# Five last node blocks handled as a set at the end of a graph network's third pass

## Chip, cores and metric

The kernel runs on one core of one Trainium2 chip. The metric is the device time of one execution in microseconds; the median of several executions is compared. Profiled times are of one execution, counted from the start of its span.

## What is computed

Four graph layers are applied to 12500 nodes with 96 features and 200000 edges sorted by destination. Each layer takes a layer norm and a relu of x, forms messages over the edges, and adds its result to x. The change lies between the third and the fourth layer:

```python
def _L2_gnn_ref(feat, src, dst, W, b):          # third layer
    m = jax.nn.relu(feat[src]) + EPS
    ex = jnp.exp(m - seg_max[dst])
    a = ex / denom[dst]
    msg = jax.ops.segment_sum(a * m, dst, num_segments=N)
    return (feat + msg) @ W + b

x = x + _L2_gnn_ref(h, src, dst, L2_gnn_W, L2_gnn_b)
h = jnp.maximum(_layernorm(x, axis=-1), 0.0)
# fourth layer: h @ W4, two attention scores per node, edge softmax, weighted segment sum, tanh
x = x + _L3_gnn_ref(h, L3_gnn_W, L3_gnn_att_src, L3_gnn_att_dst, L3_gnn_bias, edge_index)
```

## The kernel before

Nodes lie in 98 blocks of 128 (one node per partition), edges in 1563 tiles of 128. A pass over the edges (one for each layer) runs 1664 steps in 104 iterations of 16. For each tile POOL issues an indirect DMA that gathers 128 rows of a node table in DRAM (L629); TensorE multiplies them with a one-hot matrix (L753), and VectorE adds the product to the block's sums (L1388). The gather ring of the fourth pass has 64 slots.

In the third pass the blocks are finished in an order by size, and from iteration 11 on (`WAIT`) each iteration carries a *job*: it turns the finished sums of one block into its row of the fourth pass's table. 93 of the 98 jobs run inside the loop, beside the gathers. The five that remain (`TAILN`) run after the last step. They have buffers of their own, in `gathered_rows`, and PSUM banks of their own (`job_bank`).

A job consists of these stages, tied together by three counters (`jv` for VectorE, `jp` for TensorE, `ja` for ScalarE):

- `message_rows` (VectorE): load the block's number into a register (L1429), reciprocal of the denominators (L1440), product with the numerators (L1442), sum with h (L1444). In the tail it first sets the constant ones, two memsets for each block (L1438, L1439).
- `turn` 0 and `project` 0 (TensorE, L758 and L764) with a ScalarE copy between them (L1098).
- `norm_rows` (VectorE): new x with its sum (L1452 and the accumulator's read), mean (L1454), centred rows (L1456).
- `deviation_root` (ScalarE): squares with their sum (L1103 and the accumulator's read), then the inverse root of the variance on one column: logarithm (L1105), exponential (L1107), and a Newton step in four instructions (L1108 to L1114).
- `turn` 1, ScalarE relu (L1098), `project` 1.
- `place_rows` (ScalarE): a register load of the block's number (L1117), four scaled copies out of PSUM (L1124 to L1127: the table row's features, its score, `H`, and the block's two scores), and the DMA to the table (L1129).

`with_jobs` writes out the tail stage by stage: for every stage all five blocks, one after the other, and within a stage a block's instructions stay together. Each engine works through its instructions in the order written. POOL starts the fourth pass when all 98 table DMAs have landed (`pool.wait_ge(tab_wr[L], ...)`); TensorE, ScalarE and VectorE start it when the last block is placed (`of_job(JA, "placed", ITERS, TAILN - 1)`).

Of the kernel before, what the change touches and what calls it, by code (L numbers as in the profile page):

```python
# [26 lines left out]
P = 128  # L27
# [42 lines left out]
def build(nc, z, x, src, dst, ew, eaT, w0T, b0, We, be, W1, b1, W2, b2, gamma, beta, W3, b3, W4, W4T, att, bias4, out):  # L70
    NB, SCH, SW, STEPS, ITERS, TR, DU, CH = z.NB, z.SCH, z.SW, z.STEPS, z.ITERS, z.TR, z.DU, z.CH
    ctx = ExitStack()
    with ctx:
# [350 lines left out]
        def of_job(order, name, g, i):  # L424
# [8 lines left out]
            if i is None:  # L433
                return g * total + (before + at - total * WAIT)
            return total * (ITERS - WAIT) + TAILN * before + i * len(stage) + at
# [5 lines left out]
        def with_jobs(eng, stages, load, jobs):  # L441
# [11 lines left out]
            def body(g, limit, depth):  # L453
                for j in range(RING):
                    issue(g, top + j, limit)
                    for at, late, fn in jobs:
                        if at == j and late <= depth:
                            fn(g - late if isinstance(g, int) else g + (-late), None)
# [9 lines left out]
            for at, late, fn in jobs:  # L468
                if late:
                    fn(ITERS - 1, None)  # L470
            for at, late, fn in jobs:
                for i in range(TAILN):
                    fn(ITERS + i, i)

        def job_place(i):

            return job_buffers(work[:, 8 * D:8 * D + JOB] if i is None else gathered[:, i * JOB:(i + 1) * JOB])

        def job_bank(stage, i):

            return 4 + stage if i is None else ((0, 5, 2, 7)[stage] + i) % 8
# [153 lines left out]
        def _(pe):  # L635
# [96 lines left out]
            def steps(L):  # L732
# [22 lines left out]
                def turn(which, g, i):  # L755
                    b = job_place(i)[which]
                    pe.wait_ge(jv, of_job(JV, ("input", "centred")[which], g, i))
                    pe.transpose(PS[0:D, job_bank(2 * which, i), 0:P], b, ident[:, :]).then_inc(jp, 1)  # L758

                def project(which, g, i):  # L760
                    t = job_place(i)[2 + which]
                    pe.wait_ge(ja, of_job(JA, ("copy1", "relu2")[which], g, i))
                    w = (w3, w4x)[which]
                    pe.matmul(PS[:, job_bank(2 * which + 1, i), 0:(D, D + 3)[which]], t, w[:, :], start=True, stop=True).then_inc(jp, 1)  # L764
# [14 lines left out]
                else:  # L779
                    with_jobs(pe, [(0, sum_tile)], None, [  # L780
                        (7, 0, lambda g, i: turn(0, g, i)), (10, 0, lambda g, i: project(0, g, i)),
                        (15, 0, lambda g, i: turn(1, g, i)), (1, 1, lambda g, i: project(1, g, i))])
# [116 lines left out]
            pe.wait_ge(ja, of_job(JA, "placed", ITERS, TAILN - 1))  # L899
# [4 lines left out]
        def _(act):  # L904
# [190 lines left out]
            def turned_copy(which, g, i):  # L1095
                t = job_place(i)[2 + which]
                act.wait_ge(jp, of_job(JP, ("turn1", "turn2")[which], g, i))
                act.activation(t[0:D, :], PS[0:D, job_bank(2 * which, i), 0:P], (ACT.Copy, ACT.Relu)[which]).then_inc(ja, 1)  # L1098

            def deviation_root(g, i):  # L1100
                cols = job_place(i)[5]
                act.wait_ge(jv, of_job(JV, "centred", g, i))
                act.activation(job_place(i)[0], job_place(i)[1], ACT.Square, accum_out=cols[:, 7:8]).then_inc(ja, 1)  # L1103
                act.wait_ge(ja, of_job(JA, "square", g, i))
                act.activation(cols[:, 8:9], cols[:, 7:8], ACT.Ln, bias=col[:, 5:6], scale=1.0 / D).then_inc(ja, 1)  # L1105
                act.wait_ge(ja, of_job(JA, "log", g, i))
                act.activation(cols[:, 8:9], cols[:, 8:9], ACT.Exp, scale=-0.5).then_inc(ja, 1)  # L1107
                act.activation(cols[:, 9:10], cols[:, 7:8], ACT.Identity, bias=col[:, 6:7], scale=-0.5 / D).then_inc(ja, 1)  # L1108
                act.wait_ge(ja, of_job(JA, "half", g, i))
                act.activation(cols[:, 10:11], cols[:, 8:9], ACT.Copy, scale=cols[:, 8:9]).then_inc(ja, 1)  # L1110
                act.wait_ge(ja, of_job(JA, "again", g, i))
                act.activation(cols[:, 10:11], cols[:, 10:11], ACT.Identity, bias=col[:, 7:8], scale=cols[:, 9:10]).then_inc(ja, 1)
                act.wait_ge(ja, of_job(JA, "ratio", g, i))
                act.activation(cols[:, 11:12], cols[:, 10:11], ACT.Copy, scale=cols[:, 8:9]).then_inc(ja, 1)  # L1114

            def place_rows(g, i):
                b = act.value_load(block_of_job[:, bass.DynSlice(g, 1)], min_val=0, max_val=NB - 1)  # L1117
                rows, ps = job_place(i)[4], PS[:, job_bank(3, i), :]
                act.wait_ge(jp, of_job(JP, "product2", g, i))
                if i is None:  # L1120
                    act.wait_ge(tab_wr[3], g * 16 + (16 - 16 * WAIT))
                act.wait_ge(ja, of_job(JA, "root", g, i))
                root = job_place(i)[5][:, 11:12]
# [4 lines left out]
                act.wait_ge(ja, of_job(JA, "placed", g, i))  # L1128
# [7 lines left out]
                (10, 0, lambda g, i: turned_copy(0, g, i)), (14, 0, deviation_root), (2, 1, lambda g, i: turned_copy(1, g, i)), (4, 1, place_rows)])  # L1136
# [49 lines left out]
            act.wait_ge(ja, of_job(JA, "placed", ITERS, TAILN - 1))  # L1186
# [21 lines left out]
        def _(dve):  # L1208
# [146 lines left out]
            def steps(L):  # L1355
# [59 lines left out]
                else:  # L1415
                    with_jobs(dve, [(0, one_hot), (2, add)], load_by_size, [
                        (4, 0, message_rows), (10, 0, norm_rows)])
                dve.wait_ge(added, add_base + STEPS)
# [9 lines left out]
            def message_rows(g, i):  # L1428
                dve.load(job_reg, block_of_job[:, bass.DynSlice(g, 1)])  # L1429
                b = dve.snap(job_reg, min_val=0, max_val=NB - 1)  # L1430
                e, m = A2[:, bass.DynSlice(b, 1), 0:D].rearrange("p a f -> p (a f)"), A2[:, bass.DynSlice(b, 1), D:2 * D].rearrange("p a f -> p (a f)")
                if i is None:
                    dve.wait_ge(added, g * RING + (2 * (STEPS + 1) + 1))
                else:
                    dve.wait_ge(added, 3 * (STEPS + 1))
                    if i == 0:
                        for n in range(TAILN):
                            link(dve.memset(gathered[D:D + 1, n * JOB + 2 * D:n * JOB + 2 * D + 2 * P], 1.0))  # L1438
                            link(dve.memset(job_place(n)[4][:, D:D + 1], 1.0))  # L1439
                signal(dve.reciprocal(e, e))  # L1440
                dve.wait_ge(jv, of_job(JV, "inverse", g, i))
                signal(dve.tensor_tensor(e, e, m, ALU.mult))  # L1442
                dve.wait_ge(jv, of_job(JV, "weighted", g, i))
                signal(dve.tensor_tensor(job_place(i)[0], e, one(H, b), ALU.add))  # L1444

            def norm_rows(g, i):
                if i is not None:
                    dve.load(job_reg, block_of_job[:, bass.DynSlice(g, 1)])
                b, cols = dve.snap(job_reg, min_val=0, max_val=NB - 1), job_place(i)[5]
                x = one(X, b)  # L1450
                dve.wait_ge(jp, of_job(JP, "product1", g, i))
                signal(dve.scalar_tensor_tensor(out=x, in0=x, scalar=1.0, in1=PS[:, job_bank(1, i), 0:D], op0=ALU.mult, op1=ALU.add, accum_out=cols[:, 5:6]))  # L1452
                dve.wait_ge(jv, of_job(JV, "sum", g, i))
                signal(dve.tensor_scalar(cols[:, 6:7], cols[:, 5:6], 1.0 / D, None, ALU.mult))  # L1454
                dve.wait_ge(jv, of_job(JV, "mean", g, i))
                signal(dve.tensor_scalar(job_place(i)[1], x, cols[:, 6:7], None, ALU.subtract))  # L1456
# [167 lines left out]
            link(dve.memset(job_place(None)[4][:, D:D + 1], 1.0))  # L1624
# [3 lines left out]
            dve.wait_ge(ja, of_job(JA, "placed", ITERS, TAILN - 1))  # L1628
# [161 lines left out]
```

## Time and profile before

| what | value |
|---|---|
| median of 3 executions | 8365.18 us (8362.41 to 8368.89) |
| profiled execution | 8356.49 us, its span 8354.6 us |
| POOL busy | 6000.8 us, 72% of the span |
| TensorE busy | 5559.1 us, 67% |
| VectorE busy | 5179.0 us, 62% |
| ScalarE busy | 1753.5 us, 21% |

The profile's page gives each engine's busy time, the chain of work that ended last and the costliest groups of instructions. The timeline gives start and length of each instruction, and in brackets the idle time of its engine ahead of it with what ended it. The profiled execution is 8.7 us shorter than the median of the three.

### The profile page before, as it was taken

The numbers are of one execution on the slowest core, as the hardware profiler recorded it, in microseconds if no ns is written. First come the engines' busy times: TensorE is split into PE (matmuls) and PEld (weight loads), VectorE is DVE, ScalarE is ACT, GpSimd is POOL, SyncE is SP. The second block draws the span as 40 slices with busy tenths as digits, with TensorE's granted clock in tenths as the row PEclk, the third lists the DMA queues.
The fourth block names the chain that finished last, engine by engine and source line by source line (L and its number), as shares of the span: only waits on it lengthen the run. The fifth ranks groups of instructions, "written<-read, shape, count | busy, mean of one in ns | idle before, by whom it ended". The sixth has DMA issues, their size and how long they took to land.

```text
span 8354.6 us, 181116 instructions
## 1 busy us (share of the span) xinstructions
PE 5559.1 (67%) x18689; PEld 4055.8 (49%) x18690; DVE 5179.0 (62%) x20419; ACT 1753.5 (21%) x7099; POOL 6000.8 (72%) x6306
## 2 busy tenths in 40 slices
PE   6678787787465565556736666666665777777775
PEld 4445455554344444444524555544444555555554
DVE  5555555655666666666665555555555777777777
ACT  1000000000222222222420111111113333333334
POOL 5777777777577777777437777777776777777774
PEclk7655555555555555555656666566665555555555
DMA  4433333333333333333222333333322222222222
GB/s 107 106 94 97 92 99 95 94 94 96 96 82 81 81 81 81 82 81 82 50 77 80 82 81 82 82 82 82 82 80 60 69 69 69 70 68 70 70 69 64
DMA packets 977759, 680.65 MB, mean 81 GB/s; under 512 B 749197, under 2 KB 849757, under 8 KB 977692
## 3 DMA queue, kind: packets, MB, share of 16 engines
q0 software_dynamic: 226320, 388.68, 19.2%
q10 hardware_dynamic: 579188, 256.12, 11.6%
q1 hardware_dynamic: 172184, 35.17, 2.1%
q14 instruction: 51, 0.42, 0.0%
q8 instruction: 16, 0.26, 0.0%
HBM read 564.19 MB, written 115.11 MB: 81 GB/s over the span
## 4 chain that ended last, share of the span: by engine, by line
POOL 53%; issue 26%; PE 6%; DMA 6%; DVE 4%; DVEq 2%; ACT 1%; POOLq 1%; SPq 1%; ACTq 0%
POOL gathered_rows L629 40%; POOL R L629 13%; PE PS L753 3%; DMA R<-table,staged_index 3%; DMA gathered_rows<-table,staged_index 2%; DVEq L1345 1%; DVEq L1353 1%; PE PS L741 1%; SPq L534 0%; DVE R L1440 0%; PE PS L727 0%; POOLq L627 0%; DVE work L1365 0%; PE PS L723 0%; ACT R L1197 0%
## 5 line engine op out<-in xcount | busy, mean ns | idle before, releaser
L629 POOL DMA_INDIRECT gathered_rows<-table,staged_index x4689 | 4460.2, 951 | 1694.9 <-issue 1387.2
L753 PE MATMUL PS<-gathered_rows,work 128*128 x6656 | 2106.7, 465 | 1132.9 <-DVE work L1365 536.0
L753 PEld LDWEIGHTS PS<-gathered_rows,work 128*128 128x128 f32 x6656 | 1590.2, 298 | 1910.1 <-issue 1874.4
L629 POOL DMA_INDIRECT R<-table,staged_index x1563 | 1484.2, 950 | 524.3 <-issue 451.7
L753 PE MATMUL PS<-work 128*128 128x96 f32 x3328 | 1171.4, 475 | 799.9 <-ACT work L1053 792.2
L817 PE MATMUL PS<-gathered_rows,work 128*128 128x98 f32 x3328 | 1170.8, 472 | 472.8 <-ACT gathered_rows L1182 387.4
L753 PEld LDWEIGHTS PS<-work 128*128 128x128 f32 x3328 | 834.0, 311 | 1137.5 <-ACT work L1053 1087.8
L1388 DVE TENSOR_TENSOR R<-R,PS 128x96 f32 (+1 forms) x3328 | 1012.4, 304 | 455.6 <-PE PS L753 348.6
L1365 DVE TENSOR_SCALAR work<-iota,dst_in_block 128x128 f32<-128x128 f32 x3328 | 993.5, 299 | 402.3 <-issue 392.4
L817 PEld LDWEIGHTS PS<-gathered_rows,work 128*128 128x128 f32 x3328 | 856.5, 318 | 644.8 <-ACT gathered_rows L1182 413.6
L1380 DVE TENSOR_TENSOR work<-gathered_rows,R 128x96 f32<-128x96 f32 x1664 | 434.4, 261 | 673.0 <-ACTq L980 649.1
L1388 DVE TENSOR_TENSOR X<-X,PS 128x96 f32 x1664 | 421.3, 253 | 627.3 <-PE PS L753 611.8
L1053 ACT ACTIVATE work<-work 128x96 f32<-128x96 f32 x1664 | 470.3, 283 | 1507.4 <-DVE work L1380 1428.4
L1362 DVE TENSOR_SCALAR work<-iota,dst_in_block,weight_of_step 128x128 f32<-128x128 f32 x1664 | 597.5, 360 | 179.9 <-issue 103.1
L1182 ACT ACTIVATE gathered_rows<-R,batch_columns 128x97 f32 x1664 | 609.0, 373 | 393.9 <-issue 384.6
L1721 DVE SCALAR_TENSOR_TENSOR R<-R,batch_columns,PS 128x98 f32 x1664 | 514.1, 309 | 273.7 <-PE PS L817 263.9
L741 PE MATMUL PS<-R 128*128 128x384 f32 x832 | 610.8, 835 | 28.3 <-DVEq L1470 23.6
L1710 DVE TENSOR_SCALAR work<-iota,dst_in_block 128x128 f32<-128x128 f32 x1664 | 495.1, 298 | 0.3 <-issue 0.2
L1151 ACT COPY batch_columns<-R 128x1 f32 x1664 | 297.1, 179 | 817.8 <-issue 411.3
L1648 DVE TENSOR_SCALAR work<-R,cols 128x128 bf16<-128x128 bf16 x1664 | 454.2, 274 | 22.9 <-issue 13.1
L1030 ACT COPY work<-R 128x96 f32 x98 | 26.6, 272 | 1835.2 <-issue 1438.0
L791 PE MATMUL PS<-ad_split,work 128*128 x1664 | 335.0, 202 | 58.5 <-DVE work L1648 32.2
(356 smaller groups left out, 3831.1 us busy)
## 6 DMA issues: line engine op xcount, KB each, us to landing
edge_products<-R ACTq DMA_DIRECT2D x416, 192.0 KB
R<-edge_products ACTq DMA_DIRECT2D x1664, 48.0 KB
gathered_rows<-table,staged_index POOLq DMA_INDIRECT x4689
R<-dst_rows_of_step ACTq DMA_DIRECT2D x208, 256.0 KB
R<-in_eaT ACTq DMA_DIRECT2D x416, 64.0 KB
R<-table,staged_index POOLq DMA_INDIRECT x1563
staged_index<-src_of_tile SPq DMA_DIRECT2D x588, 4.0 KB
table<-R SPq DMA_DIRECT2D x7, 1344.0 KB, 10.0
```

What stands on the lines that cost most here:

```text
L629: pool.indirect_dma_start(ering[L][:, k % SLOTS[L], 0:W], None, tab[L], bass.IndirectOffsetOnAxis(ap=ib[:, k % COLS:k % COLS + 1], axis=0) ...
L741: pe.matmul(PS[:, 4 + q % 2, 0:4 * D], eaq[:, q, :], wquad, start=True, stop=True).then_inc(ea_mm, 1)
L753: pe.matmul(PS[:, k % 4, 0:W], sel[:, k % 4, :], rhs, start=True, stop=True).then_inc(summed[L], 1)
L817: pe.matmul(PS[:, k % 4, 0:D + 2], sel[:, k % 4, :], scaled[:, k, :], start=True, stop=True).then_inc(summed[3], 1)
L1053: act.activation(msg[:, k % 4, 0:D], pre[:, k % 4, 0:D], ACT.Relu).then_inc(msg_rdy, 1)
L1182: act.activation(scaled[:, k, 0:D + 1], slot_rows(sregs[HALF:RING], k)[:, 0:D + 1], ACT.Copy, scale=pp[:, k // RING, k % RING:k % RING + 1 ...
L1362: dve.tensor_scalar(sel[:, k % 4, :], iota[:, :], dstl[:, bass.DynSlice(s, 1)], wst[:, bass.DynSlice(s, 1)], ALU.is_equal, ALU.mult).then_ ...
L1365: dve.tensor_scalar(sel[:, k % 4, :], iota[:, :], dstl[:, bass.DynSlice(s, 1)], None, ALU.is_equal).then_inc(sel_rdy, 1)
L1388: dve.tensor_tensor(ab, ab, PS[:, k % 4, 0:W], ALU.add).then_inc(added, 1)
L1648: dve.tensor_scalar(selT[:, k % 4, :], dstrows[:, k // HALF % 2, k % HALF, :], col[:, 0:1], None, ALU.is_equal).then_inc(selT_rdy, 1)
L1710: dve.tensor_scalar(sel[:, k % 4, :], iota[:, :], dstl[:, bass.DynSlice(g * SPAN + k, 1)], None, ALU.is_equal).then_inc(sel_rdy, 1)
L1721: dve.scalar_tensor_tensor(out=ab, in0=ab, scalar=facB[:, k // RING, k % RING:k % RING + 1], in1=PS[:, k % 4, 0:D + 2], op0=ALU.mult, op1= ...
```

## The change

Only the five tail blocks are handled otherwise; the loop's jobs keep their instructions. The tail is written out by itself:

- one register load of five block numbers on VectorE, and two memsets that cover all five blocks;
- each VectorE operation is issued for the five blocks in turn (five reciprocals, five products, five sums, five additions to x), and the five means are taken by one instruction;
- ScalarE issues five squares, then one logarithm and one exponential over five columns;
- the Newton step moves to VectorE, on five columns at once;
- ScalarE places only the table row (two copies and the DMA); VectorE writes `H` and the block's scores, each block after ScalarE's two copies of it;
- the three engines start the fourth pass on VectorE's counter, after its last placing.

```diff
+                    for i in TAIL:
+                        pe.wait_ge(jv, INPUT + i + 1)
+                        pe.transpose(PS[0:D, tail_bank(0, i), 0:P], tail_place[i][0], ident[:, :]).then_inc(jp, 1)
+                    for i in TAIL:
+                        pe.wait_ge(ja, COPY1 + i + 1)
+                        pe.matmul(PS[:, tail_bank(1, i), 0:D], tail_place[i][2], w3[:, :], start=True, stop=True).then_inc(jp, 1)
...
-            pe.wait_ge(ja, of_job(JA, "placed", ITERS, TAILN - 1))
+            pe.wait_ge(jv, NEWTON + 1 + 2 * TAILN)
...
+            for i in TAIL:
+                act.wait_ge(jp, TURN1 + i + 1)
+                act.copy(tail_place[i][2][0:D, :], PS[0:D, tail_bank(0, i), 0:P]).then_inc(ja, 1)
+            for i in TAIL:
+                act.wait_ge(jv, CENTRED + i + 1)
+                act.activation(tail_place[i][0], tail_place[i][1], ACT.Square, accum_out=tail_place[i][5][:, 7:8]).then_inc(ja, 1)
+            act.wait_ge(ja, SQUARE + TAILN)
+            act.activation(tail_cols[:, :, 8], tail_cols[:, :, 7], ACT.Ln, bias=col[:, 5:6], scale=1.0 / D).then_inc(ja, 1)
+            act.wait_ge(ja, ROOTS + 1)
+            act.activation(tail_cols[:, :, 8], tail_cols[:, :, 8], ACT.Exp, scale=-0.5).then_inc(ja, 1)
+            for i in TAIL:
+                act.wait_ge(jp, TURN2 + i + 1)
+                act.activation(tail_place[i][3][0:D, :], PS[0:D, tail_bank(2, i), 0:P], ACT.Relu).then_inc(ja, 1)
+            act.wait_ge(jv, NEWTON + 1)
+            for i in TAIL:
+                b = act.value_load(block_of_job[:, bass.DynSlice(ITERS + i, 1)], min_val=0, max_val=NB - 1)
+                rows, ps, root = tail_place[i][4], PS[:, tail_bank(3, i), :], tail_place[i][5][:, 11:12]
+                act.wait_ge(jp, PRODUCT2 + i + 1)
+                act.activation(rows[:, 0:D], ps[:, 0:D], ACT.Copy, scale=root)
+                act.activation(rows[:, D + 1:D + 2], ps[:, D + 1:D + 2], ACT.Copy, scale=root).then_inc(ja, 1)
+                act.wait_ge(ja, PLACED + i + 1)
+                act.dma_start(tab[3].rearrange("(b p) f -> b p f", p=P)[bass.DynSlice(b, 1), :, :].rearrange("a p f -> (a p) f"),
+                              rows[:, 0:D + 2]).then_inc(tab_wr[3], 16)
...
+            def tail_jobs():
+                dve.load(regs[0:TAILN], block_of_job[:, bass.DynSlice(ITERS, TAILN)])
...
+                link(dve.memset(tail_rows[D:D + 1, :, 2 * D:2 * D + 2 * P], 1.0))
+                link(dve.memset(tail_rows[:, :, 2 * D + 2 * P + D:2 * D + 2 * P + D + 1], 1.0))
+                for i in TAIL:
+                    signal(dve.reciprocal(e[i], e[i]))
...
+                first, half, root = tail_cols[:, :, 8], tail_cols[:, :, 9], tail_cols[:, :, 11]
+                dve.wait_ge(ja, ROOTS + 2)
+                dve.tensor_scalar(half, tail_cols[:, :, 7], -0.5 / D, -0.5 * LN_EPS, ALU.mult, ALU.add)
+                link(dve.tensor_tensor(root, first, first, ALU.mult))
+                link(dve.tensor_tensor(root, root, half, ALU.mult))
+                signal(dve.scalar_tensor_tensor(out=root, in0=root, scalar=1.5, in1=first, op0=ALU.add, op1=ALU.mult))
+                dve.wait_ge(jv, NEWTON + 1)
+                for i in TAIL:
+                    ps, root = PS[:, tail_bank(3, i), :], tail_place[i][5][:, 11:12]
+                    dve.wait_ge(ja, PLACED + i + 1)
+                    signal(dve.tensor_scalar(one(H, block[i]), ps[:, 0:D], root, None, ALU.mult))
+                    signal(dve.tensor_scalar(one(scores, block[i]), ps[:, D + 1:D + 3], root, None, ALU.mult))
```

## Rows read from the trace of the kernel before

**Rows 1.** The page: busy time by engine, then the chain by engine
```profile
PE 5559.1 (67%) x18689; PEld 4055.8 (49%) x18690; DVE 5179.0 (62%) x20419; ACT 1753.5 (21%) x7099; POOL 6000.8 (72%) x6306
POOL 53%; issue 26%; PE 6%; DMA 6%; DVE 4%; DVEq 2%; ACT 1%; POOLq 1%; SPq 1%; ACTq 0%
```
**Rows 2.** Waits of POOL after 6300 us; its gathers' durations (ns min/median/max) there
```profile
POOL R L629 <- issue: 451.7, 1482, 0.3
...
L629 POOL DMA_INDIRECT R<-table,staged_index x1555: 940/944/1472, 6309.5 to 8258.8; - x195
```
**Rows 3.** Timeline, POOL (start us, length us): fourth pass's first and last gather
```profile
6308.22 0.94 POOL L629 DMA_INDIRECT R<-table,staged_index  x1 [48.21 <-DMA table<-gathered_rows]
...
8267.53 0.94 POOL L629 DMA_INDIRECT R<-table,staged_index  x1 [0.30 <-issue]
```
**Rows 4.** Timeline, SP's index loads and ScalarE's first scaled row of pass four
```profile
6271.59 118.91 SPq L516 DMA_DIRECT2D staged_index<-src_of_tile  x12
...
6353.01 0.38 ACT L1182 ACTIVATE gathered_rows<-R,batch_columns 128x97 f32 x1 [0.89 <-issue]
```
**Rows 5.** Timeline, VectorE, from the last addition of pass three to the norm
```profile
6270.29 0.35 DVE L1388 TENSOR_TENSOR R<-R,PS 128x192 f32 x1 [0.21 <-PE PS L753]
6271.20 0.27 DVE L1438 MEMSET gathered_rows<- 1x256 f32 x1 [0.55 <-DVE R L1388]
...
6273.78 0.75 DVE L1440 RECIPROCAL R<-R  x1
...
6282.59 0.26 DVE L1444 TENSOR_TENSOR gathered_rows<-R 128x96 f32 x1 [0.16 <-DVE R L1442]
6283.87 0.25 DVE L1452 SCALAR_TENSOR_TENSOR X<-X,PS 128x96 f32 x1 [1.02 <-PE PS L764]
...
6284.16 0.15 DVE L1454 TENSOR_SCALAR gathered_rows<-gathered_rows 128x1 f32<-128x1 f32 x1
6284.35 0.27 DVE L1456 TENSOR_SCALAR gathered_rows<-X,gathered_rows 128x96 f32 x1
```
**Rows 6.** Register loads of one and of eight numbers on VectorE, ns min/median/max
```profile
L1429 DVEq TENSOR_LOAD <-rows_of_step x98: 302/328/336, 4517.1 to 6280.7; - x98
...
L1353 DVEq TENSOR_LOAD <-rows_of_step x208: 809/810/825, 4296.3 to 6262.6; - x104
```
**Rows 7.** Timeline, VectorE: two neighbours in the loop, no wait between them
```profile
6221.19 0.26 DVE L1444 TENSOR_TENSOR work<-R 128x96 f32 x1 [0.16 <-DVE R L1442]
6221.36 0.28 DVE L1365 TENSOR_SCALAR work<-iota,dst_in_block 128x128 f32<-128x128 f32 x1
```
**Rows 8.** Timeline, TensorE: the five first projections of the tail
```profile
6283.14 2.29 PE L764 MATMUL PS<-w,gathered_rows 97*128 97x96 f32 x10
```
**Rows 9.** Timeline, ScalarE: the tail's roots
```profile
6284.66 0.28 ACT L1103 ACTIVATE gathered_rows<-gathered_rows 128x96 f32<-128x96 f32 x1 [1.00 <-DVE gathered_rows L1456]
...
6285.07 0.29 ACT L1105 ACTIVATE gathered_rows<-gathered_rows,cols 128x1 f32<-128x1 f32 x1
6285.39 0.20 ACT L1107 ACTIVATE gathered_rows<-gathered_rows 128x1 f32<-128x1 f32 x1
...
6295.10 0.91 ACT L1098 ACTIVATE gathered_rows<-PS 96x128 f32<-96x128 f32 x5
```
**Rows 10.** Timeline, ScalarE: placing the first tail block, and the last one's DMA
```profile
6296.19 0.34 ACT L1124 ACTIVATE gathered_rows<-PS,gathered_rows 128x96 f32<-128x96 f32 x1 [0.18 <-PE PS L764]
6296.43 0.25 ACT L1125 ACTIVATE gathered_rows<-PS,gathered_rows 128x1 f32<-128x1 f32 x1
...
6296.80 0.27 ACT L1127 ACTIVATE node_scores<-PS,gathered_rows 128x2 f32 x1
6297.23 0.34 ACTq L1129 DMA_DIRECT2D table<-gathered_rows  x1
6298.23 0.34 ACT L1124 ACTIVATE gathered_rows<-PS,gathered_rows 128x96 f32<-128x96 f32 x1 [1.16 <-PE PS L764]
...
6305.37 0.34 ACTq L1129 DMA_DIRECT2D table<-gathered_rows  x1
```

More of the change, by code:

```diff
@@ L432, in of_job @@
             at = stage.index(name) + 1
-            if i is None:
-                return g * total + (before + at - total * WAIT)
-            return total * (ITERS - WAIT) + TAILN * before + i * len(stage) + at
+            return g * total + (before + at - total * WAIT)
+        JV0, JP0, JA0 = (sum(len(o) for o in order.values()) * (ITERS - WAIT) for order in (JV, JP, JA))
+        TURN1, PRODUCT1, TURN2, PRODUCT2 = (JP0 + n * TAILN for n in range(4))
+        COPY1, SQUARE, ROOTS, RELU2, PLACED = JA0, JA0 + TAILN, JA0 + 2 * TAILN, JA0 + 2 * TAILN + 2, JA0 + 3 * TAILN + 2
+        INVERSE, WEIGHTED, INPUT, SUM, MEANS, CENTRED, NEWTON = (JV0 + n for n in (
+            0, TAILN, 2 * TAILN, 3 * TAILN, 4 * TAILN, 4 * TAILN + 1, 5 * TAILN + 1))
+        TAIL = range(TAILN)
         def PAUSES(*fns):
@@ L469, in with_jobs, with tail_bank @@
                 if late:
[L470 to L481, printed above, removed]
+                    fn(ITERS - 1)
+        job = job_buffers(work[:, 8 * D:8 * D + JOB])
+        tail_place = [job_buffers(gathered[:, i * JOB:(i + 1) * JOB]) for i in TAIL]
+        tail_rows = gathered[:, 0:TAILN * JOB].rearrange("p (n j) -> p n j", j=JOB)
+        tail_cols = tail_rows[:, :, 3 * D + 2 * P + 4:3 * D + 2 * P + 16]
+        def tail_bank(stage, i):
+            return ((0, 5, 2, 7)[stage] + i) % 8
         @block.sync
@@ L1093, in _, with turned_copy @@
             sregs = [act.alloc_register(f"act_slot{k}") for k in range(RING)]
[L1095 to L1104, printed above, removed]
+            def turned_copy(which, g):
+                act.wait_ge(jp, of_job(JP, ("turn1", "turn2")[which], g))
+                act.activation(job[2 + which][0:D, :], PS[0:D, 4 + 2 * which, 0:P], (ACT.Copy, ACT.Relu)[which]).then_inc(ja, 1)
@@ L1426, in _, with message_rows @@
             job_reg = dve.alloc_register("dve_job_block")
-            def message_rows(g, i):
+            def message_rows(g):
                 dve.load(job_reg, block_of_job[:, bass.DynSlice(g, 1)])
                 b = dve.snap(job_reg, min_val=0, max_val=NB - 1)
[L1431 to L1439, printed above, removed]
+                e, m = one(A2[:, :, 0:D], b), one(A2[:, :, D:2 * D], b)
+                dve.wait_ge(added, g * RING + (2 * (STEPS + 1) + 1))
@@ L1440, in message_rows @@
                 signal(dve.reciprocal(e, e))
-                dve.wait_ge(jv, of_job(JV, "inverse", g, i))
+                dve.wait_ge(jv, of_job(JV, "inverse", g))
                 signal(dve.tensor_tensor(e, e, m, ALU.mult))
[L1443 to L1449, printed above, removed]
+                dve.wait_ge(jv, of_job(JV, "weighted", g))
@@ L1627, in _ @@
             dve.wait_ge(s_rloaded, 16 * 7)
-            dve.wait_ge(ja, of_job(JA, "placed", ITERS, TAILN - 1))
+            dve.wait_ge(jv, NEWTON + 1 + 2 * TAILN)
             dve.sem_inc(added, 1)
```

95 lines of the change are left out of this document (63 added, 32 removed).

## The prediction

> **What bounds the kernel now.** The page comes first: POOL is busy for 72% of the span, and more than half of the chain that ended last is POOL's [rows 1]. Its work is the gathers, so the reader should ask what POOL waits for. After 6300 us it waits for no engine for longer than the 0.3 us between two gathers, and a gather takes 0.94 us in the median [rows 2]. The fourth pass's 1563 gathers run from 6308.22 to 8267.53 us, one each (8267.53 - 6308.22) / 1562 = 1.254 us [rows 3]. So whatever moves POOL's first gather of that pass moves its last by as much, and the end with it, as the work behind the last gather does not change. One place is left: ahead of that first gather POOL had been idle for 48.21 us, released by the write of the table from the tail's buffers [rows 3]. The last addition of the third pass ends at 6270.29 + 0.35 = 6270.64, so 37.6 us pass from there to the first gather [rows 3, 5]. This is the change's whole field: 0.45% of the span.
>
> Who is last inside those 37.6 us is read from the timelines in order. VectorE works from 6271.20 to 6282.85 (five times reciprocal, product, sum, each waiting for the one before) [rows 5]. ScalarE's roots run from 6284.66 to 6295.10 [rows 9], and its placing from 6296.19 to the last table DMA at 6305.37 [rows 10]. From that DMA to POOL's gather 2.85 us pass [rows 3, 10].
>
> **The change, stage by stage.** "Gain" is time on this path.
>
> 1. Constants and numbers. Before: 6270.64 to the first reciprocal at 6273.78, 3.14 us, with ten memsets (the wide one 0.27 us) from 6271.20 on [rows 5]. After: one load of five numbers. One number costs 0.33 us and eight 0.81 [rows 6], so five cost about 0.33 + 4 x 0.07 = 0.61, 0.28 more. The load stays behind the last addition, as VectorE handles it in order. The two memsets write the same elements: the wide one at most 5 x 0.27 = 1.35 us, likely less, as each of the five paid a start; I take 1.5 us for both with their waits, in place of 6273.78 - 6271.20 = 2.58. New length 0.56 + 0.28 + 1.5 = 2.34, **gain 0.8** (bounds 0.4 to 1.2).
>
> 2. Reciprocal, product, sum. Before 6273.78 to 6282.85, 9.07 us, or some 1.87 for each block, in which the loads of the block numbers and the waits on VectorE's own results lie [rows 5]. After, each operation finds its input finished some operations ago, and neighbours overlap. The loop shows such a pair: a sum of 0.26 us starts at 6221.19 and the next instruction at 6221.36, 0.17 later [rows 7]. So ten short operations cost 0.18 each, and five reciprocals 0.75 less an overlap of 0.06: 3.45 + 1.8 + 0.08 (the last one's end) = 5.33, **gain 3.7** (bounds 2.7 to 4.0: no overlap, or all of 0.09).
> The Trainium skill ("VectorE: DVE Perf Modes", section "The DRAIN you can't avoid") says that the next operation does not start until the pipeline is empty, and that chaining without semaphores does not help. By that rule neighbours would not overlap; the pair in the trace does overlap, and the rule is a rival below.
>
> 3. From the last sum to ScalarE's first square. Transposes, copies and first projections of the early blocks now come while the later sums run, as before; from the last sum's end to the first addition to x stay 6283.87 - 6282.85 = 1.02 us [rows 5]. Before, the first root started 6284.66 - 6283.87 = 0.79 after that addition, and the other four norms lay beside the roots [rows 5, 9]. After, one instruction takes all five means, so all five additions come first. They follow the projections, of which five (ten records) took 2.29 us [rows 8], so one each 0.45 us: 4 x 0.45 = 1.8 us. **Loss 1.8**. If the five projections ran at the speed of the busy loop, it could be 1.2.
>
> 4. Roots. Before: first square to the first placing, 6296.19 - 6284.66 = 11.53 us [rows 9, 10]; one block's root about 2.1 us. After: five squares, each with an accumulator read; 6285.07 - 6284.66 = 0.41 from square to logarithm [rows 9], which overlap lowers to some 0.36: 1.8 us. Then logarithm to exponential 6285.39 - 6285.07 = 0.32, exponential 0.20, wider by four columns at no visible price [rows 9]. Then VectorE's Newton step: four operations on five columns; the nearest row is the mean, 0.15 us long and 0.19 from start to next start [rows 5]: 0.76, and twice 0.05 for the passage between engines (ScalarE's square started 0.04 after the centred rows ended [rows 5, 9]). Then ScalarE's register load, now behind a wait: after a DMA it takes 6298.23 - (6297.23 + 0.34) = 0.66 until the next copy [rows 10]. Sum 1.8 + 0.05 + 0.32 + 0.20 + 0.86 + 0.66 = 3.9 us. The relus (0.91 us for five) and the second projections lie under the Newton step: the first projection is ready 6296.19 - 6295.10 = 1.09 after the first relu starts [rows 9, 10], which is before 0.86 + 0.66. Their cover is thin: without the Newton step they would be last 0.4 us sooner. **Gain 11.5 - 3.9 = 7.6** (bounds 6.9 to 8.2).
>
> 5. Placing. Before, 6305.37 - 6296.19 = 9.18 us: a period of 6298.23 - 6296.19 = 2.04 four times and 1.04 to the last DMA [rows 10]. After, two of four copies go: the last copy ended at 6296.80 + 0.27 = 6297.07 and will end with the second at 6296.43 + 0.25 = 6296.68 [rows 10], 0.39 less for each block: 5 x 0.39, **gain 1.95** (bounds 0.5 to 3: the register load could grow with fewer instructions to cover it, or the dynamic address that `H` and the scores needed could have cost time too).
> VectorE's half comes behind each of ScalarE's pairs. Its two operations (0.27 and 0.15 by the nearest rows [rows 5]) are done long before the next pair, and the last of them about 0.5 us after ScalarE's last copy, at about the time of ScalarE's last DMA.
>
> 6. The new wait. TensorE, ScalarE and VectorE start the fourth pass when VectorE has placed the last block; behind it are ScalarE's loads of edge rows, and VectorE's preparation. POOL does not wait for it. Its cover is the ring of 64 slots: POOL needs a slot back 64 x 1.254 = 80 us after its first gather, at 6388.5, and the first rows are scaled at 6353.01 [rows 3, 4], so over 30 us are left. SP's index loads were issued at 6271.59 [rows 4], 25 us or so before POOL will need them. Priced at nothing.
>
> Sum: 0.8 + 3.7 - 1.8 + 7.6 + 1.95 = 12.3 us. The 37.6 us become 25.3. Against the profiled execution's own time this is 8356.5 - 12.3 = 8344.2; the median of the runs is 8.7 us longer than that execution, and nothing in the change touches what makes that difference, so the forecast is 8365.2 - 12.3 = **8352.9 us**, 0.15% less. All low bounds together give 8.7 us, all high ones (with the 1.2 of stage 3) 15.2.
>
> **Rivals.**
> (a) No overlap on VectorE, the page's rule in this kernel: stage 2 would cost 5 x 0.75 + 10 x 0.26 = 6.35 in place of 5.33, so 1.0 less gain: 8353.9. Against it stands the loop's pair [rows 7]. Chance 0.05.
> (b) Placing is bound by what surrounds the copies (register load, wait, DMA issue), and the Newton step takes 0.3 us an operation. Stage 5 gains nothing and stage 4 loses 0.5: 12.3 - 2.4 = 9.9, 8355.3. For it: only 1.04 of the 2.04 us period is copies and their wait [rows 10]. Chance 0.11.
> (c) The end does not follow POOL's start, because something else becomes the last condition of the fourth pass (index loads, preparation, the new wait): 8365. Against it: the slacks of step 6. Chance 0.05.
> (d) Slower: the gathers' pace in the fourth pass. POOL and VectorE would meet in another phase. Gathers take 944 ns in the median and up to 1472 [rows 2]; the break-even is 12.3 / 1563 = 7.9 ns for each gather, and at 20 ns the pass is 31 us longer: 8384. Against it: the spacing is almost constant over 1959 us [rows 3], and everything on the three engines shifts together, to within half a microsecond. Chance 0.03.
>
> **Chances and range.** The forecast as worked out has 0.73; the four rivals 0.24; 0.03 is left for a gain above all bounds. A difference of 0.2%, or 16.7 us, is about what a measurement of this kernel can tell from no change. The forecast lies inside it by 4.4 us, and the runs shown differ from their median by up to 3.7 us, so from the forecast's own share some 0.1 ends beyond it. Together: faster 0.12, same 0.85, slower 0.03. The bounds of the sum give 8350.0 to 8356.5; with 3.7 us of the runs to either side 8346.3 to 8360.2, which takes in (a) and (b). Rounded outward I give 8345 to 8361.5.
>
> **What would show it.** In the profile after: about 25 us from the last addition to POOL's first gather; five reciprocals 0.7 apart; additions to x 0.45 apart; one logarithm; about 3.9 us from the first square to the first placing; a placing period near 1.65 us; VectorE's last placing about at ScalarE's last DMA; POOL's spacing still 1.254 us. The forecast is wrong if operations in turn show gaps of a semaphore's length, if ScalarE's first placing waits for the second projection and not for the Newton step, if POOL's pace shifts by more than 3 ns, or if its first gather is released by something other than the table's last write.

## The result, and the profile after

| | median | runs |
|---|---|---|
| before | 8364.45 us (8358.49 to 8370.27) | 20 |
| after | 8351.75 us (8344.77 to 8356.04) | 20 |

The ratio is 0.9985, 95% interval 0.9979 to 0.9991. The time fell by 12.7 us; the forecast was 12.3 us, to 8352.9. The interval allows a gain of 8 to 18 us, so the total alone says little about the single stages. The profile does, as the stretch at stake has only some hundred instructions. The profiled execution after took 8351.46 us, its span 8349.6.

The waits of POOL after 6290 us, of the kernel after (engine, line, what it waited for, us in total, times, longest), answer to [rows 2, 3]:

```profile
POOL R L632 <- issue: 454.7, 1492, 0.3
POOL R L632 <- DMA table<-gathered_rows: 34.8, 1, 34.8
POOL R L632 <- SPq L539: 21.3, 70, 0.3
```

The one long wait was 48.2 us and is 34.8. Nothing else holds POOL for more than 0.3 us. The timeline of VectorE after, from the last addition of the third pass (start, length, in brackets the idle time before) answers to [rows 5]:

```profile
6276.38 0.35 DVE L1422 TENSOR_TENSOR R<-R,PS 128x192 f32 x1 [0.21 <-DVE R L1422]
6277.91 1.12 DVE L1489 MEMSET gathered_rows<- 1x1280 f32 x1 [1.17 <-issue]
6279.11 0.06 DVE L1490 MEMSET gathered_rows<- 128x5 f32 x1
6279.31 3.20 DVE L1492 RECIPROCAL R<-R  x5
6282.43 0.86 DVE L1495 TENSOR_TENSOR R<-R  x5
6283.21 0.93 DVE L1498 TENSOR_TENSOR gathered_rows<-R 128x96 f32 x5
6285.33 0.26 DVE L1502 SCALAR_TENSOR_TENSOR X<-X,PS 128x96 f32 x1 [1.20 <-PE PS L789]
...
6287.03 0.26 DVE L1502 SCALAR_TENSOR_TENSOR X<-X,PS 128x96 f32 x1 [0.17 <-PE PS L789]
...
6287.54 0.99 DVE L1508 TENSOR_SCALAR gathered_rows<-X,gathered_rows 128x96 f32 x5
6289.89 0.17 DVE L1511 TENSOR_SCALAR gathered_rows<-gathered_rows 128x5 f32<-128x5 f32 x1 [1.36 <-ACT gathered_rows L1157]
6289.97 0.16 DVE L1512 TENSOR_TENSOR gathered_rows<-gathered_rows 128x5 f32<-128x5 f32 x1
6290.16 0.17 DVE L1513 TENSOR_TENSOR gathered_rows<-gathered_rows 128x5 f32<-128x5 f32 x1
6290.37 0.17 DVE L1514 SCALAR_TENSOR_TENSOR gathered_rows<-gathered_rows 128x5 f32<-128x5 f32 x1
```

Five reciprocals took 3.20 us together, where five of 0.75 us each, one behind the other, are 3.75. Their durations (ns min/median/max, first and last start) show two parts of that:

```profile
L1492 DVE RECIPROCAL R<-R x5: 694/695/752, 6279.3 to 6281.8; - x5
```

The first lasts 0.75 us; the others are recorded with 0.69 and start every 0.61, so neighbours overlap by 0.08 us and the later ones are 0.06 shorter besides. The five additions to x come every 0.43 us, at the pace of the projections. The timeline of ScalarE after answers to [rows 9, 10]:

```profile
6287.84 0.28 ACT L1153 ACTIVATE gathered_rows<-gathered_rows 128x96 f32<-128x96 f32 x1 [2.73 <-DVE gathered_rows L1508]
...
6289.31 0.30 ACT L1155 ACTIVATE gathered_rows<-gathered_rows,cols 128x5 f32<-128x5 f32 x1
6289.65 0.21 ACT L1157 ACTIVATE gathered_rows<-gathered_rows 128x5 f32<-128x5 f32 x1
6289.76 0.91 ACT L1160 ACTIVATE gathered_rows<-PS 96x128 f32<-96x128 f32 x5
6291.14 0.34 ACT L1166 ACTIVATE gathered_rows<-PS,gathered_rows 128x96 f32<-128x96 f32 x1 [0.47 <-PE PS L795]
6291.38 0.25 ACT L1167 ACTIVATE gathered_rows<-PS,gathered_rows 128x1 f32<-128x1 f32 x1
6291.80 0.34 ACTq L1169 DMA_DIRECT2D table<-gathered_rows  x1
6292.75 0.34 ACT L1166 ACTIVATE gathered_rows<-PS,gathered_rows 128x96 f32<-128x96 f32 x1 [1.12 <-PE PS L795]
...
6298.16 0.34 ACTq L1169 DMA_DIRECT2D table<-gathered_rows  x1
```

And POOL's first and last gather of the fourth pass:

```profile
6300.90 0.94 POOL L632 DMA_INDIRECT R<-table,staged_index  x1 [34.84 <-DMA table<-gathered_rows]
...
8262.42 0.95 POOL L632 DMA_INDIRECT R<-table,staged_index  x1 [0.30 <-issue]
```

Stage by stage, from the last addition's end (6270.64 before, 6276.73 after):

| stage | before | forecast | after |
|---|---|---|---|
| 1 to the first reciprocal | 3.14 | 2.34 | 2.58 |
| 2 to the end of the last sum | 9.07 | 5.33 | 4.83 |
| 3 to the first square | 1.81 | 3.61 | 3.70 |
| 4 to the first placing | 11.53 | 3.9 | 3.30 |
| 5 to the last table DMA | 9.18 | 7.2 | 7.02 |
| 6 to POOL's first gather | 2.85 | 2.85 | 2.74 |
| sum | 37.58 | 25.3 | 24.17 |

The stretch became 13.4 us shorter, but the profiled spans differ by only 5.0. The rest of that difference lies elsewhere: in the profile after the third pass ended 6.1 us later, and the fourth pass's gathers took 1961.5 us in place of 1959.3. Both vary from execution to execution: over all profiles of this study, which have the same third pass, its last addition ended anywhere from 6270.3 to 6281.8 us. Two single profiles can't be compared by their spans here; the stretches can, and the medians. The stretch of the same tail repeats to 0.2 us: 24.17, 24.19, 24.33 and 24.21 us in four profiles of this study.

### The profile page after: what moved, and what is told of

The parts are those of the page before. It is cut to its first block, busy times and chain, and to the rows that moved or that the text cites. A ratio compares the mean times of both kernels' runs of the same rounds, so it can differ in the third digit from the quotient of the medians.

```text
span 8349.6 us, 181053 instructions
## 1 busy us (share of the span) xinstructions
PE 5550.0 (66%) x18689; PEld 4049.5 (48%) x18690; DVE 5173.1 (62%) x20421; ACT 1743.3 (21%) x7061; POOL 6004.2 (72%) x6306
## 4 chain that ended last, share of the span: by engine, by line
POOL 54%; issue 26%; PE 6%; DMA 5%; DVE 4%; DVEq 2%; POOLq 1%; ACT 1%; SPq 1%; ACTq 0%
POOL gathered_rows L632 41%; POOL R L632 13%; PE PS L756 3%; DMA R<-table,staged_index 2%; DMA gathered_rows<-table,staged_index 2%; DVEq L1379 1%; DVEq L1387 1%; PE PS L744 1%; PE PS L730 0%; POOLq L630 0%; SPq L537 0%; DVE work L1399 0%; DVE R L1468 0%; PE PS L684 0%; PE PS L726 0%
```

## The experiments

The *stretch* below is the time from the end of the third pass's last addition to POOL's first gather of the fourth pass. The theory under test is that of the prediction: the stages lie on one path, and the end follows POOL's first gather one to one. The rival is that the end hangs on something else, and the gain of the medians is the passes' own. Each kernel is the changed one with the edit shown. "Before" is the median of the kernel before, timed in the same session; rows with the same number there were timed together.

| run | stretch | median | before |
|---|---|---|---|
| the changed kernel again | 24.19 | 8352.02 | 8366.81 |
| roots by block | 32.78 | 8358.91 | 8361.10 |
| messages by block | 26.67 | 8352.65 | 8361.10 |
| wait after each | 27.54 | 8353.43 | 8361.10 |
| placing by ScalarE | 26.08 | 8350.43 | 8361.10 |
| delay in the tail | 44.30 | 8372.28 | 8366.81 |
| preparation, 2 more | 24.33 | 8350.48 | 8366.81 |
| preparation, 6 more | 24.21 | 8368.52 | 8366.81 |
| numbers ahead | 21.16 | 8344.11 | 8361.30 |
| DMAs by SyncE | 21.47 | 8344.49 | 8361.30 |
| DMAs by SyncE, loads later | 18.99 | 8348.96 | 8362.06 |
| numbers ahead, loads later | 20.70 | 8345.22 | 8362.06 |

The kernel before has medians from 8361.1 to 8366.8 us in these sessions, so medians are compared within a session, and ten or eleven executions of a kernel don't resolve 2 or 3 us. What such a part is worth is read from the stretch; only the roots, the delay and the six memsets below are large enough for the median.

### One part undone: the roots

```diff
             for i in TAIL:
+                cols, at = tail_place[i][5], SQUARE + 7 * i
                 act.wait_ge(jv, CENTRED + i + 1)
-                act.activation(tail_place[i][0], tail_place[i][1], ACT.Square, accum_out=tail_place[i][5][:, 7:8]).then_inc(ja, 1)
+                act.activation(tail_place[i][0], tail_place[i][1], ACT.Square, accum_out=cols[:, 7:8]).then_inc(ja, 1)
+                act.wait_ge(ja, at + 1)
+                act.activation(cols[:, 8:9], cols[:, 7:8], ACT.Ln, bias=col[:, 5:6], scale=1.0 / D).then_inc(ja, 1)
...
```

> The changed kernel with one part undone: the roots go back to ScalarE block by block (square, logarithm, exponential and four Newton instructions for each of five blocks). Stage theory (the change's parts add up on one path, and the end follows POOL's first gather of the fourth pass one to one): first square to first placing 11.5 us in place of 3.3, the stretch from the last addition of the third pass to POOL's first gather 24.2 + 8.2 = 32.4 us, time 8351.8 + 8.2 = 8360. Rival (the stretch is not what sets the end, the measured gain comes from the pace of the passes): the stretch grows but the time stays near 8352.

The stretch was 32.78 us and the median 8358.9. The first square to the first placing took 6292.93 - 6281.40 = 11.53 us, as before the change, and 8.2 us more than with it. This one part carries more than half of the gain. The loss of it appears in the end time: the three other kernels of its session have stretches 5.2 to 6.7 us shorter and medians 5.5 to 8.5 us lower.

### One part undone: the messages' order

```diff
                 for i in TAIL:
                     signal(dve.reciprocal(e[i], e[i]))
-                for i in TAIL:
-                    dve.wait_ge(jv, INVERSE + i + 1)
+                    dve.wait_ge(jv, INVERSE + 3 * i + 1)
                     signal(dve.tensor_tensor(e[i], e[i], m[i], ALU.mult))
...
```

> The changed kernel with reciprocal, product and sum again block by block, each waiting for the one before, but with the one load and the two memsets kept. Stage theory: 5 x (0.75 + 0.15 + 0.26 + 0.16 + 0.26) = 7.9 us in place of 4.83, the stretch from last addition to first gather 27.3 us, time about 8355. Rival (neighbours on VectorE do not gain from standing in turn, most of stage 2's gain came from the dropped loads of block numbers, four times 0.31): the stage 4.8 to 6.3 us, the stretch at most 25.7.

VectorE's timeline of that kernel, one block and the next one's first operation:

```profile
6280.41 0.75 DVE L1492 RECIPROCAL R<-R  x1
6281.30 0.26 DVE L1494 TENSOR_TENSOR R<-R  x1
6281.72 0.26 DVE L1496 TENSOR_TENSOR gathered_rows<-R 128x96 f32 x1 [0.16 <-DVE R L1494]
6281.90 0.75 DVE L1492 RECIPROCAL R<-R  x1
```

A block takes 1.49 us, as its sum and the next block's reciprocal still overlap by 0.08; the stage took 7.5 us in place of 4.83, the stretch 26.67. It is nearer to the stage theory (7.9 and 27.3) than to the rival (at most 6.3 and 25.7). The dropped loads of block numbers account for the rest of stage 2: 9.07 - 7.5 = 1.6 us, the order for 2.7.

### A wait after each operation, the order kept

```diff
                 for i in TAIL:
                     signal(dve.reciprocal(e[i], e[i]))
+                    dve.wait_ge(jv, INVERSE + i + 1)
                 for i in TAIL:
-                    dve.wait_ge(jv, INVERSE + i + 1)
                     signal(dve.tensor_tensor(e[i], e[i], m[i], ALU.mult))
+                    dve.wait_ge(jv, WEIGHTED + i + 1)
...
```

> The changed kernel, order kept (five reciprocals, five products, five sums), but after each of the fifteen VectorE waits for that operation's own end. Stage theory (the gain of operations in turn is that no operation waits for a result just made): each operation costs its length and a wait of 0.16 us, 5 x 0.91 + 10 x 0.42 = 8.75 us in place of 4.83, the stretch 28.1 us. Rival (a pipeline that empties after every operation, so that a wait costs nothing more): 5 x 0.75 + 10 x 0.26 = 6.35 us, the stretch 25.7.

```profile
6276.06 4.33 DVE L1492 RECIPROCAL R<-R  x5
6280.54 1.86 DVE L1495 TENSOR_TENSOR R<-R  x5
...
6284.21 0.26 DVE L1498 TENSOR_TENSOR gathered_rows<-R 128x96 f32 x1 [0.15 <-DVE gathered_rows L1498]
```

The stage took 6284.47 - 6276.06 = 8.4 us and the stretch 27.54, nearer to the stage theory (8.75 and 28.1) than to the rival (6.35 and 25.7). So standing in turn is worth nothing by itself; what it gives is that no operation waits for a result just made.

### One part undone: placing

```diff
-                act.activation(rows[:, D + 1:D + 2], ps[:, D + 1:D + 2], ACT.Copy, scale=root).then_inc(ja, 1)
+                act.activation(rows[:, D + 1:D + 2], ps[:, D + 1:D + 2], ACT.Copy, scale=root)
+                act.activation(H[:, bass.DynSlice(b, 1), :].rearrange("p a f -> p (a f)"), ps[:, 0:D], ACT.Copy, scale=root)
+                act.activation(scores[:, bass.DynSlice(b, 1), :].rearrange("p a f -> p (a f)"), ps[:, D + 1:D + 3], ACT.Copy, scale=root).then_inc(ja, 1)
...
```

VectorE's five placings are gone, and the fourth pass waits for ScalarE's counter.

> The changed kernel with placing by ScalarE alone, four copies for each block, and the fourth pass waiting for ScalarE's counter. Stage theory: placing period 1.59 + 0.39 = 1.98 us, the stretch 24.2 + 2.0 = 26.2 us, time about 8354. Rival (load, wait and DMA issue bound the placing, the copies do not): period 1.6 to 1.7, the stretch 24.2 to 24.5.

The period was 6294.58 - 6292.59 = 1.99 us in place of 1.59, and the stretch 26.08: the two copies cost 0.40 us a block. The median, 8350.4, does not show the 2 us.

### Does the end follow the start?

Two kernels: the changed one as it is, as the base of its session, and the same with this delay in VectorE's tail:

```diff
+                spare = gathered[:, TAILN * JOB:TAILN * JOB + 320]
+                link(dve.memset(spare, 1.0))
+                for _ in range(9):
+                    link(dve.reciprocal(spare, spare))
```

> The changed kernel as it is, beside the next three on one chip, as their base. Both theories: the stretch from last addition to POOL's first gather 24.2 us, the kernel before slower by 10 to 15 us.

> The changed kernel with a known delay in the tail: after the memsets VectorE makes a memset and nine reciprocals of 320 unused columns, each waiting for the one before. A reciprocal of 96 columns takes 0.75 us, so one takes about 2.5 and all about 24 us. Stage theory: first gather later by as much, and the end too: time + 24 us, about 8376. Rival (the fourth pass has slack, its end does not follow its first gather): less than half of it, 8352 to 8364.

The changed kernel again had a stretch of 24.19 us and was 14.8 us faster than the kernel before. The delay lasted 20.1 us and not 24 (nine reciprocals in 19.65 us), and the median rose by 20.3 us over the changed kernel's in the same session. All of it reached the end. The rival falls.

### How much does the ring cover?

```diff
-            link(dve.memset(A3[:, :, :], 0.0))
+            for _ in range(7):
+                link(dve.memset(A3[:, :, :], 0.0))
```

The other of the two runs has `range(3)`.

> The changed kernel with the 8.06 us memset of the sums in VectorE's preparation of the fourth pass made three times and not once: VectorE and all that follows it 16 us later, POOL's first gather where it was. Theory of the prediction (the ring of 64 slots covers over 30 us of lateness): POOL never waits for a slot, the time stays within 2 us of the changed kernel's. Rival (preparation is as much on the path as POOL's start, and the new wait with it): + 16 us, 8368.

> The changed kernel with that memset seven times, so VectorE 48.4 us later. Theory of the prediction: the cover of about 35 us is used up, POOL waits for a slot at its 65th gather for some 14 to 20 us, and the time grows by about as much, 8366 to 8372. Rival (preparation on the path throughout): + 48 us, 8400. Second rival (the cover is the whole pass): no change.

With two more memsets, which made VectorE some 20 us later, POOL waited for nothing but the table, and the median was 1.5 us below the changed kernel's, within the scatter. With six more, POOL's timeline shows one stall, at the 65th gather:

```profile
6398.24 0.94 POOL L632 DMA_INDIRECT R<-table,staged_index  x1 [12.36 <-SPq L539]
```

The fourth pass's gathers took 1972.9 us and not 1960.1, and the median rose by 16.5 us. VectorE was later than planned, as each memset is preceded by 2.07 us of idle time:

```profile
6311.63 8.06 DVE L1707 MEMSET R<- 128x9604 f32 x1 [2.07 <-issue]
6321.76 8.06 DVE L1707 MEMSET R<- 128x9604 f32 x1 [2.07 <-issue]
```

That is 6 x 10.13 = 60.8 us, of which 12.4 came through to POOL, less than the 14 to 20 expected. VectorE's preparation has some 48 us of cover, not 35. ScalarE's first scaled row, of the changed kernel and of this one, tells the two parts apart:

```profile
6345.59 0.38 ACT L1216 ACTIVATE gathered_rows<-R,batch_columns 128x97 f32 x1 [0.89 <-issue]
...
6394.53 0.38 ACT L1216 ACTIVATE gathered_rows<-R,batch_columns 128x97 f32 x1 [0.89 <-issue]
```

From POOL's first gather (6300.90 and 6306.00) that is 44.7 and 88.5 us, 43.8 more. So 17 of the 60.8 us were gone before the scaling, as VectorE's preparation had been early, and the ring swallowed 43.8 - 12.4 = 31. In the changed kernel the new wait on VectorE's counter is therefore on no path.

### Numbers loaded ahead

```diff
+            act.load(sregs[0:TAILN], block_of_job[:, bass.DynSlice(ITERS, TAILN)])
             for i in TAIL:
                 act.wait_ge(jp, TURN1 + i + 1)
...
-                b = act.value_load(block_of_job[:, bass.DynSlice(ITERS + i, 1)], min_val=0, max_val=NB - 1)
+                b = act.snap(sregs[i], min_val=0, max_val=NB - 1)
```

VectorE's load moves ahead of the third pass's steps in the same way.

> The changed kernel with the block numbers loaded ahead: VectorE loads its five before the third pass's steps, ScalarE its five in one load while it waits for the first transposes, and no load stands behind a wait. Theory A (the load with what surrounds it makes 0.6 us of the placing period of 1.59 us and bounds the first placing too): the idle time before the memsets falls from 1.17 to about 0.55 us, the first placing comes 0.3 us sooner, where it then waits for the second projection, the period falls to 1.0 us or a little above, the stretch from last addition to first gather from 24.2 to 20.9 us, the time by 3.3. Theory B (the load costs only its own 0.30 us): the period 1.3 us, the stretch 22.1, the time by 2.1.

ScalarE's timeline of that kernel:

```profile
6284.93 0.91 ACT L1161 ACTIVATE gathered_rows<-PS 96x128 f32<-96x128 f32 x5
6286.02 0.34 ACT L1167 ACTIVATE gathered_rows<-PS,gathered_rows 128x96 f32<-128x96 f32 x1 [0.18 <-PE PS L795]
...
6287.14 0.34 ACT L1167 ACTIVATE gathered_rows<-PS,gathered_rows 128x96 f32<-128x96 f32 x1 [0.62 <-PE PS L795]
```

The period fell from 1.59 to 1.10 us, and the first placing came 1.09 us after the first relu, as before the change [rows 9, 10], and not 6291.14 - 6289.76 = 1.38. So in the changed kernel the load behind the Newton step was last there, not the projection that the waits name (`PE PS L795` in the row of 6291.14). The chain of the changed kernel says so too (start, length, what; `ACTq L1163` is the load and what belongs to it):

```profile
6289.86 0.81 ACT gathered_rows L1160 x5
6290.67 0.19 ACTq L1163
6290.89 0.15 ACTq L1163
6291.09 0.05 issue
6291.14 0.34 ACT gathered_rows L1166
```

The chain puts the relus (`L1160`, to 6290.67) ahead of the load. The load began before they had ended, at 6290.57, which is 0.03 us after the end of the Newton step (6290.37 + 0.17 = 6290.54) that it waits for.

Theory A holds: the stretch is 21.16 us, 3.0 less.

### DMAs by SyncE, and a collision

```diff
+                if L == 3:
+                    numbers = [sp.value_load(block_of_job[:, bass.DynSlice(ITERS + i, 1)], min_val=0, max_val=NB - 1) for i in TAIL]
+                    for i, b in enumerate(numbers):
+                        sp.wait_ge(ja, PLACED + i + 1)
+                        sp.dma_start(tab[3].rearrange("(b p) f -> b p f", p=P)[bass.DynSlice(b, 1), :, :].rearrange("a p f -> (a p) f"),
+                                     tail_place[i][4][:, 0:D + 2]).then_inc(tab_wr[3], 16)
...
```

The numbers are loaded ahead as in the kernel just shown, and ScalarE's wait and issue for each block are gone.

> As the run with the numbers ahead, and the five table DMAs are issued by SyncE, which has its numbers loaded before and waits for ScalarE's counter; ScalarE neither waits for its own copies nor issues. Theory A (placing is then bound by the second projections, 0.49 us each): last DMA issued some 2.6 us after the first placing, in place of 7.0, the stretch 24.2 - 0.6 - 0.3 - 4.4 = 18.9 us, the time 5 us below the changed kernel's. Theory B (SyncE's issue with its dynamic address takes as long as ScalarE's, about 1 us each): the stretch 20.9 us, as in the run before.

Both theories missed. The five DMAs were issued in 2.45 us, as theory A has it, but the stretch stayed at 21.47. Three timelines of that kernel in one, SyncE, ScalarE and POOL:

```profile
6291.43 2.45 SPq L585 DMA_DIRECT2D table<-gathered_rows  x5
...
6293.46 0.37 ACTq L1223 DMA_DIRECT2D R<-last_edges_of_step  x1
6293.86 0.46 ACTq L1190 DMA_DIRECT2D R<-dst_rows_of_step  x1
...
6298.90 0.98 POOL L638 DMA_INDIRECT R<-table,staged_index  x1 [32.17 <-DMA table<-gathered_rows]
```

From the end of the last issue to the gather pass 6298.90 - 6293.88 = 5.0 us, where the changed kernel has 6300.90 - 6298.50 = 2.4. In that time ScalarE sends the fourth pass's large loads (416 KB, 256 KB and smaller ones). The next kernel makes them wait:

```diff
+            act.wait_ge(tab_wr[3], 16 * NB + 16)
             act.dma_start(lasts, last_dram).then_inc(s_nbl, 16)
```

> As the run with the DMAs by SyncE, and ScalarE's loads for the fourth pass (the last edges, 416 KB, and after them the destination rows, 256 KB each) wait until all table DMAs have landed. In the run before they were issued at the same time as the last table DMA, and POOL's first gather came 5.4 us after its issue in place of 2.7. Theory (the loads share the DMA engines with the last table writes and delay them): first gather 2.7 to 2.9 us after the last table DMA, the stretch from last addition to first gather 21.5 - 2.6 = 18.9 us, the loads' lateness of 3 us covered by the ring, the time 2 to 3 us below that run's. Rival (SyncE's queue itself is slow to land): 5.4 us stay, the stretch 21.5, the time the same.

```profile
6294.98 2.45 SPq L585 DMA_DIRECT2D table<-gathered_rows  x5
...
6299.25 0.34 ACTq L1224 DMA_DIRECT2D R<-last_edges_of_step  x1
...
6299.96 0.94 POOL L638 DMA_INDIRECT R<-table,staged_index  x1 [30.11 <-DMA table<-gathered_rows]
```

Now 6299.96 - 6297.43 = 2.5 us: the loads had delayed the table's last writes. The stretch is 18.99 us, half of what it was before the change. Its median of 11 runs, 8349.0, is higher than that of the kernel with the collision, 8344.5, though the stretch is 2.5 us shorter. The two were timed in different sessions, beside a kernel before at 8362.1 and 8361.3, and its executions spread from 8339.3 to 8354.6. The ratios to the kernel before are 0.9979 and 0.9978 (each to within 0.0009), so the expected 2 to 3 us are not shown in time, and which of the two is faster stays open.

The same wait in the kernel in which ScalarE issues the table's DMAs:

> As the run with the numbers ahead (ScalarE issues the table DMAs itself), with the same wait ahead of the loads. There the loads were issued 0.44 us after the last table DMA, on the same queue. Theory (the table's 49 KB are on their way by then): first gather still 2.6 to 2.8 us after the last table DMA, the stretch 21.2, the time the same within 1 us. Rival (the collision costs here too): 2.0 us or less, the stretch 20.4.

From the last table DMA to the gather passed 6302.52 - 6300.15 = 2.37 us, against 2.84 without the wait. Neither number was met: the collision is there too, but smaller, about 0.45 us. All eleven profiles in which ScalarE sends the loads right behind the table have 2.71 to 2.91 us there, the kernel before (2.85) and the changed one (2.74) among them, so they very likely pay it too; the wait was tried in one of them only.

## Why the prediction was right

**What bounds, and where.** Right, and shown. The end follows POOL's first gather: 20.1 us of delay gave 20.3 us. Taking the stretch away from the median leaves 8326.9 us for the kernel before, 8327.6 for the one after, and 8323 to 8330 for all the others but the one with six more memsets; this scatter of 7 us is too wide to confirm a part of 2 or 3 us.

**Stage 1.** Forecast gain 0.8, measured 0.56. That is inside its bounds (0.4 to 1.2). The load of five numbers took 0.62 us, as worked out (0.61). Between it and the memset another 0.5 us passed, where one load had 0.2: checking five numbers for their range (0.14 us in the chain) and what follows was not priced. The memset took 1.12 us, less than the bound of 1.35.

**Stage 2.** Forecast gain 3.7 with a bound of 4.0; measured 4.24. Its mechanism held and its size was too small: the stage took 4.83 us for 5.33. Two thirds of the miss are the reciprocals. I took 0.06 us off each, at most 0.09, from the overlap of a pair of short operations; they came every 0.62 on average (6279.31 to 6282.43), 0.13 less than 0.75. The overlap proper was 0.08, inside the bound; that the later ones are themselves shorter was in no term. The other third are the short operations, taken at 0.18 us and done every 0.16 and 0.17.
The Trainium skill ("VectorE: DVE Perf Modes", section "The DRAIN you can't avoid") has the next operation wait for an empty pipeline, and a semaphore after each cost nothing extra. The same section adds that a next operation which is not held starts earlier; the prediction weighed the first sentence without this one. The runs agree with the addition: fifteen operations without a wait took 4.83 us, where emptying after each would be 6.35. They disagree on the semaphore: with a wait after each, the fifteen took 8.4 us, 3.6 more. For these operations the measurement decides.

**Stage 3.** Forecast loss 1.8, measured 1.9. The additions came every 0.43 us, for 0.45, but the first of them 1.19 us after the last sum's end, for 1.02.

**Stage 4.** Forecast gain 7.6 with a bound of 8.2; measured 8.23. Three terms were too large: the squares follow each other every 0.27 us, not 0.36, and the Newton step's middle operations take 0.20 us from start to start, but its first two only 0.08, so the step took 0.65 us; and from its end to the first placing 0.60 passed, for 0.66 and a passage of 0.05. That ScalarE's load would be last, later than the projection by some 0.4 us, held by 0.3; the waits of the profile named the projection, the chain went through the load, and the run without the load settled it.

**Stage 5.** Forecast gain 1.95, measured 2.16. VectorE's last placing ended at 6298.48, 0.3 us after the last table DMA was issued, as forecast.

**Step 6.** Right that the new wait costs nothing; the ring alone covers 31 us, for "over 30", and with the slack ahead of the scaling it is 48. Its other face was missed: the loads behind that wait can delay the table's last writes. In this change that moved nothing to speak of (2.74 us from the last DMA to the gather, for 2.85 before).

The misses did not cancel: stages 2, 4, 5 and the end of the stretch came out 0.50, 0.60, 0.18 and 0.11 us shorter than forecast, stages 1 and 3 longer by 0.24 and 0.09, and the stretch as a whole 1.1 shorter (24.2 for 25.3). That the medians fell by 12.7 us, within half a microsecond of the forecast 12.3 and nearer to it than the stretch's own 13.4, is luck: their interval is 8 to 18. Of the rivals, (a) fell with the overlap, (b) with the period of 1.59 us, the 0.40 us that two copies cost, and a Newton step of 0.65 us, (c) with the delay. (d) had its condition unmet: the fourth pass's gathers took 1957 to 1962 us in all kernels in which POOL did not stall, before and after alike.

## What to carry to other kernels

When an engine that paces a pass waits once for a tail of small dependent operations, add up that tail instruction by instruction: here this gave a stretch of 38 us to 1.1 us, while twenty executions of each kernel left the gain in the median anywhere from 8 to 18. Issue the operations for all blocks in turn, so that nothing waits for a result just made, and take one-column work for all blocks in one instruction; then look at what is left between them, as register loads behind a wait and DMA issues on the same engine were worth another 5 us of the stretch (24.2 to 19.0). And before moving the last write forward, see which transfers start at that moment.

## What was not expected

- A reciprocal of 96 columns on VectorE lasts 0.75 us behind a wait; in a row the second and later ones are recorded with 0.69 and start every 0.61. One of 320 columns lasts 2.15 us, so some 6.25 ns a column (an estimate: 1.40 us for 224 more columns). By it 96 columns are 0.60, and in a row the fixed part of some 0.15 us would be hidden.
- A wait on VectorE's own last result costs 0.15 us where the next instruction's address comes from a register (0.16 and 0.15 in the rows above), and 0.03 where it is fixed: `L1512` ends at 6290.13, `L1513` starts at 6290.16. In the kernel with a wait after each operation the chain shows 0.06 us of register instructions between a reciprocal's end and the next one's start, with 0.03 ahead of them and 0.05 behind. It looks as if the address is worked out behind the wait; no run separates this from other causes.
- Loads of 416 and 256 KB and what follows them, issued together with the last of five 49 KB writes, delayed POOL's start by 2.5 us; issued 0.44 us later, by 0.45.
